# Four of sixteen input products of a state-space scan made by GpSimd from rows of B spread over the partitions

### What is the reference?

```python
Bm = x_dbl[..., DT_RANK:DT_RANK + D_STATE]
Cm = x_dbl[..., DT_RANK + D_STATE:]
A = -jnp.exp(A_log)
def step(h, inp):
    dt_t, B_t, C_t, u_t = inp
    dA = jnp.exp(dt_t[:, :, None] * A)
    h = dA * h + dt_t[:, :, None] * B_t[:, None, :] * u_t[:, :, None]
    y = jnp.einsum('bdn,bn->bd', h, C_t)
    return (h, y)
```

### What was edited?

For states 6, 9, 12 and 14 GpSimd makes the product dt u B, in SBUF, ahead of the read-out three states earlier. The rows of B come from a copy in HBM: ScalarE copies 64 rows of the projection from PSUM to `xf`, one transfer writes them to `rows_b`, queued between the hi and the mid stack transfers, and four transfers, queued behind the lo ones, spread one row per chunk over 32 partitions each. For these states TensorE selects no B, VectorE makes no product, and ScalarE writes the decay into the free PSUM banks, once the scan two states earlier is done; the scan takes its decays from PSUM and its inputs from SBUF. Some semaphores are merged, with the counts adapted.

```diff
+        BY_POOL, LEAD = (6, 9, 12, 14), 3
+        xf = sb2("xf", [2 * 32, T])
+        bs = sb2("bs", [P, 2, T])
+        bu = sb2("bu", [P, 2, T])
+        def by_dve(n):
+            return n + 1 - sum(g <= n for g in BY_POOL)
...
-                if 3 < n + 2 < NS:
+                if 3 < n + 2 < NS and n + 2 not in BY_POOL:
                     b_select(eng, n + 2)
...
         def decay(eng, n):
+            if n in BY_POOL:
+                eng.wait_ge(scan_done, n - 1)
+                S.activation(banks(b_bank(n)), dt[:, :], ACT.Exp, scale=An[:, n:n + 1]).then_inc(da_done, 1)
+                return
...
             eng.wait_ge(xd_ps, HALVES)
+            S.activation(xf[:, :], PS[0:2 * 32, 2:4, :].rearrange("p k n -> p (k n)"), ACT.Copy).then_inc(xf_ready, 1)
             S.activation(xhi[:, :], banks(2), ACT.Copy).then_inc(hi_ready, 1)
...
-                if n + 3 < NS:
+                if n + 2 in BY_POOL:
+                    decay(eng, n + 2)
+                if n + 3 < NS and n + 3 not in BY_POOL:
                     decay(eng, n + 3)
...
-            eng.wait_ge(bu_done, n + 1)
+            if n in BY_POOL:
+                j = BY_POOL.index(n)
+                eng.wait_ge(bu_pool, j + 1)
+                decays, inputs = banks(b_bank(n)), bu[:, j % 2, :]
+            else:
+                eng.wait_ge(bu_done, by_dve(n))
+                decays, inputs = da[:, n % RING, :], banks(b_bank(n))
...
+        def pool_product(eng, j):
+            eng.wait_ge(bs_in[j % 2], 16 * (j // 2 + 1))
+            if j >= 2:
+                eng.wait_ge(scan_done, BY_POOL[j - 2] + 1)
+            G.tensor_tensor(bu[:, j % 2, :], dtu[:, :], bs[:, j % 2, :], ALU.mult).then_inc(bu_pool, 1)
...
             for n in range(1, NS):
-                products(eng, n)
+                if n not in BY_POOL:
+                    products(eng, n)
                 scan(eng, n)
...
             for n in range(NS - 1):
+                if n + LEAD in BY_POOL:
+                    pool_product(eng, BY_POOL.index(n + LEAD))
                 read_out(eng, n)
...
+            def spread_b(j):
+                n = BY_POOL[j]
+                if j >= 2:
+                    eng.wait_ge(bu_pool, j - 1)
+                row = rows_b.rearrange("(k q n) t -> k q n t", k=2, n=N8)[n // N8, :, n % N8, :]
+                eng.dma_start(bs[:, j % 2, :], row.unsqueeze(1).broadcast_to([Q, DI, T])).then_inc(bs_in[j % 2], 16)
             for p, ready in enumerate((hi_ready, mid_ready, xlo_ready)):
+                if p == 1:
+                    eng.wait_ge(xf_ready, 1)
+                    eng.dma_start(rows_b, xf[:, :]).then_inc(xf_out, 16)
...
+            eng.wait_ge(xf_out, 16)
+            for j in range(len(BY_POOL)):
+                spread_b(j)
```

More of the change, by code:

```diff
@@ L195, in program @@
 def program(nc, inp, out):
+    rows_b = nc.dram_tensor("rows_b", (64, T), F32, kind="Internal").ap()
     ctx = ExitStack()
@@ L1357, in program @@
         xo_ready = sem("xo_ready")
[L1358 to L1361, removed]
+        lc_ps = sem("lc_ps")
+        lsq_ready = sem("lsq_ready")
+        lv_ps = sem("lv_ps")
+        lr_ready = sem("lr_ready")
         lo_ready = sem("lo_ready")
@@ L1386, in program @@
         cs_ready = sem("cs_ready")
+        xf_ready = sem("xf_ready")
+        xf_out = sem("xf_out")
+        bs_in = [sem(f"bs_in{i}") for i in range(2)]
+        bu_pool = sem("bu_pool")
         bu_done = sem("bu_done")
@@ L1398, in program @@
         mix_ready = sem("mix_ready")
-        rot_ready = sem("rot_ready")
-        wpjc_ps = sem("wpjc_ps")
         pjb_ps = sem("pjb_ps")
@@ L1430, in norm0_pe @@
             eng.wait_ge(xg_ready[2], 1)
-            E.matmul(PS[:, BK_CEN[0], 0:PAD + SIDE], K["centre"], xgo[:, LATE:], start=True, stop=True).then_inc(lc_ps[0], 1)
+            E.matmul(PS[:, BK_CEN[0], 0:PAD + SIDE], K["centre"], xgo[:, LATE:], start=True, stop=True).then_inc(lc_ps, 1)
             eng.wait_ge(xg_ready[2], 2)
@@ L1436, in norm0_pe @@
             E.matmul(PS[:, BK_CEN[1], PAD:SIDE], K["centre"], xgo[:, 0:LATE], start=True, stop=True,
-                     skip_group_check=True).then_inc(lc_ps[0], 1)
+                     skip_group_check=True).then_inc(lc_ps, 1)
             eng.wait_ge(wpjc_ready, 1)
             for s in range(2):
-                eng.wait_ge(lsq_ready[0], s + 1)
+                eng.wait_ge(lsq_ready, s + 1)
                 n = IN_CP[s].stop - IN_CP[s].start
-                E.matmul(PS[:, BK_VAR[s], 0:n], K["chavg"], csq[:, IN_CP[s]], start=True, stop=True).then_inc(lv_ps[0], 1)
+                E.matmul(PS[:, BK_VAR[s], 0:n], K["chavg"], csq[:, IN_CP[s]], start=True, stop=True).then_inc(lv_ps, 1)
         def norm0_act(eng):
             for s in range(2):
-                eng.wait_ge(lc_ps[0], s + 1)
+                eng.wait_ge(lc_ps, s + 1)
                 n = IN_CP[s].stop - IN_CP[s].start
-                S.activation(csq[:, IN_CP[s]], PS[:, BK_CEN[s], 0:n], ACT.Square).then_inc(lsq_ready[0], 1)
+                S.activation(csq[:, IN_CP[s]], PS[:, BK_CEN[s], 0:n], ACT.Square).then_inc(lsq_ready, 1)
             for s in range(2):
-                eng.wait_ge(lv_ps[0], s + 1)
+                eng.wait_ge(lv_ps, s + 1)
                 n = IN_CP[s].stop - IN_CP[s].start
                 act_link(eng, S.activation(crs[:, IN_CP[s]], PS[:, BK_VAR[s], 0:n], ACT.Ln, bias=K["eps"]))
-                S.activation(crs[:, IN_CP[s]], crs[:, IN_CP[s]], ACT.Exp, scale=-0.5).then_inc(lr_ready[0], 1)
+                S.activation(crs[:, IN_CP[s]], crs[:, IN_CP[s]], ACT.Exp, scale=-0.5).then_inc(lr_ready, 1)
         def taken_off(part, ready):
@@ L1464, in norm1_act @@
             for s in range(2):
-                eng.wait_ge(lc_ps[1], s + 1)
-                S.activation(lsq[:, 1, COLS[s]], PS[:, BK_LC[s], 0:SPAN // 2], ACT.Square).then_inc(lsq_ready[1], 1)
+                eng.wait_ge(lc_ps, HALVES + s + 1)
+                S.activation(lsq[:, 1, COLS[s]], PS[:, BK_LC[s], 0:SPAN // 2], ACT.Square).then_inc(lsq_ready, 1)
             for s in range(2):
-                eng.wait_ge(lv_ps[1], s + 1)
+                eng.wait_ge(lv_ps, HALVES + s + 1)
                 act_link(eng, S.activation(lrs[:, 1, COLS[s]], PS[:, BK_LV[s], 0:SPAN // 2], ACT.Ln, bias=K["eps"]))
-                S.activation(lrs[:, 1, COLS[s]], lrs[:, 1, COLS[s]], ACT.Exp, scale=-0.5).then_inc(lr_ready[1], 1)
+                S.activation(lrs[:, 1, COLS[s]], lrs[:, 1, COLS[s]], ACT.Exp, scale=-0.5).then_inc(lr_ready, 1)
         def pre_pe(eng, s):
@@ L1486, in b_select @@
                 eng.wait_ge(scan_done, n - 1)
-            if n >= B_DIRECT and (n % N8 == 0 or n == B_DIRECT):
+            if n == B_DIRECT or n == N8:
                 eng.wait_ge(stacked[B_STACK + n // N8], 16 * PARTS)
@@ L1549, in l2_pe @@
             E.matmul(PS[:, 6, 0:1], wpj0[:, :, :], nb[:, :], start=True, stop=True).then_inc(pjb_ps, 1)
-            E.matmul(PS[:, 5, 0:P], K["centre"], wpj[:, :, :], start=True, stop=True).then_inc(wpjc_ps, 1)
+            E.matmul(PS[:, 5, 0:P], K["centre"], wpj[:, :, :], start=True, stop=True).then_inc(pjb_ps, 1)
             keep_warm(7, BK_Y)
@@ L1616, in l2_pe @@
             for s in range(2):
-                eng.wait_ge(rot_ready, s + 1)
-                shaped(K["centre"], BK_LC, rot, s, True).then_inc(lc_ps[1], 1)
+                eng.wait_ge(mix_ready, 2 + s + 1)
+                shaped(K["centre"], BK_LC, rot, s, True).then_inc(lc_ps, 1)
             for s in range(2):
-                eng.wait_ge(lsq_ready[1], s + 1)
+                eng.wait_ge(lsq_ready, HALVES + s + 1)
                 E.matmul(PS[:, BK_LV[s], 0:SPAN // 2], K["chavg"], lsq[:, 1, COLS[s]], start=True,
-                         stop=True).then_inc(lv_ps[1], 1)
+                         stop=True).then_inc(lv_ps, 1)
                 shaped(wpjc[:, :], BK_PJ, mix, s, False)
@@ L1695, in products @@
         def products(eng, n):
-            eng.wait_ge(b_full, n + 1)
+            eng.wait_ge(b_full, by_dve(n))
             V.tensor_tensor(banks(b_bank(n)), dtu[:, :], banks(b_bank(n)), ALU.mult).then_inc(bu_done, 1)
@@ L1702, in scan @@
             eng.wait_ge(da_done, n + 1)
-            eng.wait_ge(bu_done, n + 1)
+            if n in BY_POOL:
[5 more added lines that the diff above has]
+                decays, inputs = da[:, n % RING, :], banks(b_bank(n))
             if n >= RING:
                 eng.wait_ge(hc_done, n - RING + 1)
-            V.tensor_tensor_scan(hS[:, n % RING, :], da[:, n % RING, :], banks(b_bank(n)), 0.0,
-                                 ALU.mult, ALU.add).then_inc(scan_done, 1)
+            V.tensor_tensor_scan(hS[:, n % RING, :], decays, inputs, 0.0, ALU.mult, ALU.add).then_inc(scan_done, 1)
+        def pool_product(eng, j):
[3 more added lines that the diff above has]
+            G.tensor_tensor(bu[:, j % 2, :], dtu[:, :], bs[:, j % 2, :], ALU.mult).then_inc(bu_pool, 1)
         def read_out(eng, n):
@@ L1732, in l2_dve @@
```

(11 more changed lines are left out.)

### What did one profiled run look like?

The page is one execution under the profiler, slowest core; times in us unless marked ns, Lnnn a source line. Parts: engine busy times, 40 slices in busy tenths (PEclk is TensorE's granted clock), DMA queues, the critical chain, the costliest instruction groups (busy, mean ns, idle before and its releaser), DMA issues. The chain is left out here.

```text
span 195.7 us, 2885 instructions; the slowest of 8 cores (193.5 to 195.7 us)
## 1 busy us (share of the span) xinstructions
PE 163.9 (84%) x1085; PEld 78.6 (40%) x1089; DVE 149.4 (76%) x234; ACT 101.6 (52%) x165; POOL 88.1 (45%) x59
## 2 busy tenths in 40 slices
PE   0889996999999979989999979867465576999992
PEld 0255542222122114676366432643242334437480
DVE  0578299699999999957633699999999999953700
ACT  2003877689844163342056898875755746604110
POOL 2000019999999209602005604776757667500000
PEclk9999999999999999999999999999999999999998
DMA  5992001710555000000120024000000000000002
GB/s 154 251 313 92 0 0 27 164 30 0 111 107 107 3 0 0 3 0 2 11 100 0 0 51 98 17 0 0 0 0 0 0 3 2 0 0 0 0 0 57
DMA packets 2894, 8.33 MB, mean 43 GB/s; under 512 B 512, under 2 KB 1024, under 8 KB 2560
## 3 DMA queue, kind: packets, MB, share of 16 engines
q1 hardware_dynamic: 2720, 8.01, 16.3%
q10 hardware_dynamic: 160, 0.13, 0.3%
HBM read 4.47 MB, written 0.26 MB: 24 GB/s over the span
## 5 line engine op out<-in xcount | busy, mean ns | idle before, releaser
L1716 POOL TENSOR_TENSOR hc<-hS,cs 128x1024 f32<-128x1024 f32 (+1 forms) x17 | 35.6, 2097 | 23.0 <-ACT cs L1638 10.5
L696 POOL TENSOR_TENSOR ue<-eT,vT 128x1024 f32<-128x1024 f32 x16 | 31.1, 1984 | 27.0 <-DVE ue L986 27.0
L1706 DVE TENSOR_TENSOR_SCAN hS<-da,PS 128x1024 f32<-128x1024 f32 x16 | 36.6, 2286 | 1.5
L889 PE MATMUL PS<-ue,taps 128*32 128x512 f32 x256 | 30.8, 598 | 3.2 <-issue 3.2
L1513 PE MATMUL PS<-cst,hc 128*128 128x128 f32 x104 | 14.2, 278 | 15.5 <-POOL hc L1716 15.5
L1638 ACT ACTIVATE cs<-PS 128x1024 f32<-128x1024 f32 x15 | 15.4, 1024 | 14.4 <-PE PS L1507 14.4
L958 DVE TENSOR_TENSOR on<-PS,rdT 128x1024 f32<-128x1024 f32 x16 | 19.4, 1215 | 2.6 <-issue 1.3
L968 DVE STREAM_TRANSPOSE oTs<-on 128x1024 f32<-128x1024 f32 x16 | 19.9, 1245 | 0.5
L1513 PEld LDWEIGHTS PS<-cst,hc 128*128 128x128 f32 x104 | 11.2, 140 | 21.4 <-POOL hc L1716 21.4
L1698 DVE TENSOR_TENSOR PS<-dtu,PS 128x1024 f32<-128x1024 f32 x16 | 19.3, 1208 | 0.0
L1631 ACT ACTIVATE da<-dt,An 128x1024 f32<-128x1024 f32 x16 | 18.3, 1142 | 0.0
(11 more groups left out here) (315 smaller groups left out, 278.0 us busy)
## 6 DMA issues: line engine op xcount, KB each, us to landing
ue<-ue SPq DMA_DIRECT2D x5, 512.0 KB, 4.2
x<-in_x SPq DMA_DIRECT2D x4, 512.0 KB, 7.6
cst<-in_consts SPq DMA_DIRECT2D x1, 512.0 KB, 10.8
rope<-in_rope SPq DMA_DIRECT2D x1, 512.0 KB, 4.3
pb<-in_pack_b SPq DMA_DIRECT2D x1, 414.0 KB, 10.3
sel<-in_select SPq DMA_DIRECT2D x1, 288.0 KB, 11.0
taps<-in_band SPq DMA_DIRECT2D x1, 256.0 KB, 9.4
stack<-xhi SPq DMA_DIRECT2D x4, 64.0 KB, 2.0
```

The costliest lines, as they stand in the source:

```text
L696: G.tensor_tensor(*weighted(s, hh), ALU.mult).then_inc(u_pool, 1)
L889: ins = E.matmul(PS[32 * c:32 * c + 32, bank + r, :], taps[:, hh * HH + c, r, :], ue[:, at:at + 2, hh * HH + c, :], start=True, stop=True, ...
L1706: V.tensor_tensor_scan(hS[:, n % RING, :], da[:, n % RING, :], banks(b_bank(n)), 0.0, ALU.mult, ALU.add).then_inc(scan_done, 1)
L1716: G.tensor_tensor(hc[:, n % HC_RING, a], hS[:, n % RING, a], cs[:, n % CS_RING, a], ALU.mult).then_inc(hc_done, 1)
```

### What were the times without the change?

| what | before |
|---|---|
| median of 3 runs, us | 198.43 (197.76 to 199.19) |
| profiled execution, its own time, us | 197.51 |
| its span on the slowest core (core 4), us | 195.7 |
| busy: PE / DVE / ACT / POOL, us | 163.9 / 149.4 / 101.6 / 88.1 |
| first scan starts, last read-out on VectorE starts, us | 116.07, 170.99 |
| between 130 and 160 us: DVE / ACT / POOL / PE busy, us | 29.20 / 18.45 / 20.19 / 17.57 |
| mean granted clock of TensorE, core 4 | 0.995 |

### What did the forecast say?

VectorE bounds the loop before, GpSimd after: 124.8 + 33.2 + 9.4 = 167.4, plus 2 us of waits, 169.4 us against 170.0. VectorE's 4.8 us saving is partly given back and the end stays: 198.5 us, range 196.0 to 200.6.

### Faster or slower?

Slower: a run takes 3.7% more time than it did.

The changed kernel takes 205.83 us (median of 5 runs, 204.72 to 206.02) against 198.63 us before (197.76 to 200.84, 5 runs): a ratio of 1.0366, interval 1.0305 to 1.0428. It is slower, by more than the predicted range held.

A forecast was written before the change was run, and what follows sets the result against it.

The forecast's parts named there:

- GpSimd's sum: GpSimd from the read-out of state 1: start 124.8, read-out stretch 33.2, products 9.4, waits 2, ending at 169.4 us against 170.0.
- 2 us of waits for copies of C: On GpSimd: an estimated 2 us more, as TensorE selects those copies only behind the sum of the read-out before.
- the place of the other transfers in the queue: One more issue, about 0.6 us, ahead of xmid and xlo; with ScalarE's extra copy GpSimd's stretch starts some 1.3 us later.
- TensorE's terms: At the loop's end: transposition back, sums of 13 and 14 and selection of 15 in order, 6.8 us from 165.1 to 171.9.
- late selections of B: On TensorE for states 10, 13 and 15: held up by GpSimd's lateness, so VectorE gives back 2 to 3 us.
- the transposition of the sum at the end: On TensorE at the loop's end: begun about 0.3 us later, leaving the end where it was.
- VectorE was the limit before: In the scan loop before the change: sixteen scans of 2.29 us and fifteen products of 1.21 us, almost without a gap.
- the removal of four products: On VectorE in the scan loop: four products of 1.21 us taken off, 4.8 us.
- GpSimd becomes the limit: In the scan loop after the change: GpSimd's work ends at 169.4 us against 170.0 before.
- The order of TensorE's last sums gives the end: At the loop's end: last sums and selection stand in order, 6.8 us, and leave the end where it was.
- The rival on the slow side: Lateness passes through TensorE's order more than once, last sum 2.5 us later, 201.0 us; slower by over 1% had chance 0.18.

### Why was the prediction wrong?

The forecast was no change, 198.5 us in a range of 196.0 to 200.6; measured were 205.83 us. The main cause of the slowdown is the first transfer of spread rows, which ran at a DMA share of 0.25 and kept GpSimd waiting (3.4 us on the slowest core, 2.1 to 3.4 us on the eight), together with TensorE's half clock around the waits that GpSimd's lateness made. With other rows spread early and filler matmuls in TensorE's waits the kernel took 199.02 us, ratio 1.0030 (0.9999 to 1.0060), and its scan loop 57.0 us on the median core, as before the change (56.98), against 63.3 us with the change.

- **The step that failed first: GpSimd's sum had no term for the arrival of the rows of B.** It added read-outs, products and 2 us of waits for copies of C, and ended GpSimd's work at 169.4 us, where it had ended at 170.0; on the slowest core it ended at 176.7. The prediction priced the place of the other transfers in the queue and took the spread rows as there when GpSimd came for them. They weren't: issued at 123.5 us, the first reached GpSimd at 133.5, where GpSimd was free at 130.1. The rope table, of the same 512 KB, took 4.3 us from issue to landing. While the spreads run, the trace shows a DMA share of 0.25, and with each spread made by four transfers of one row to 32 partitions it rose to 0.8, GpSimd did not wait, and the kernel took 202.01 us, ratio 1.0148. In the change the outer dimension of the source is the four chunks. The Trainium skill's page "DMA: Bandwidth & Descriptors", in "Why a DMA increments its semaphore by 16 and not by 1" (How many engines), says that the slowest dimension longer than one sets how many of the 16 engines a transfer uses, the largest number up to 16 that divides it in source and target: 4 for this source, 16 for one row given to 32 partitions. The trace's shares of 0.25 and 0.8 agree with that rule.
- **The second step that failed: TensorE's terms went in at full clock.** Before the change TensorE waited at most 1.44 us for a read-out, and the clock stayed up. With the change, around waits of up to 6.1 us, the granted clock stood at about 0.5 of 2.4 GHz, its lower level of 1.2 GHz: a sum took 1.97 us instead of 1.09, a selection 1.06 instead of 0.60. Both stand on a ring: GpSimd's read-out needs a copy of C, the selection for that copy stands behind TensorE's sum of an earlier read-out, and VectorE's product stands behind the same sums. So the 2 us that the prediction gave to waits for copies of C were 4.3 to 6.3 us on the eight cores, 6.0 on the slowest; with the 3.4 us for the transfer that accounts for GpSimd's end. With the fillers alone, and the transfer as late, three cores kept the full clock: these waits were 2.0 us there, and the loop was longer than before by 2.3 to 2.75 us, GpSimd's wait for the transfer and no more. With early rows but no fillers the loop took 59.9 us, with both 57.0, so the clock is worth 2.9 us even without the late transfer. No term for a slow clock was in the sum, and the range to the slow side, 200.6 us, had room for neither failed step. That the clock has two levels is also what the Trainium skill's page "TensorE: Matmul & The Clock Gate", in "What's actually happening", states.
- **What followed from the two.** VectorE was to give back 2 to 3 us before late selections of B and gave back 9.6 us; the transposition of the sum at the end was to begin 0.3 us later and began 7.75 us later, so the end did not stay where it was.
- **What held.** VectorE was the limit before, and the removal of four products saved it 4.8 us: with GpSimd's products left out, its last read-out came 50.1 us after the first scan instead of 54.9. GpSimd becomes the limit: with the transfers early and the clock up it is busy 29.19 of 30 us, and it waits 2.1 us for copies of C. The return before late selections of B was 2.3 us there. The order of TensorE's last sums gives the end: the transposition back began 49.3 us after the first scan, 49.1 before the change, and the gate multiplication 57.0 us after it, in both. So the sum fits a kernel whose transfers come in time and whose TensorE keeps its clock.
- **The rival on the slow side.** It was named as lateness that passes through TensorE's order more than once, 201.0 us. The path was right (VectorE waited 9.6 us for selections that stood behind held-up sums), but the first lateness came from a transfer, and a slow clock came on top. Order alone is not the cause: with the selections put one sum earlier the kernel took 207.14 us.

Two things stay open. Not tried was the kernel with both mends on the true rows of B; early and chunked spreads gave the same time (202.21 and 202.01 us), but the run with both mends read other rows. And no run shows which of TensorE's waits bring the clock down: on the slowest core of the change, of two sums that each waited 2.66 us, one took 1.97 us and the other 1.09.

### What carries over to other kernels?

A product handed to an engine with time to spare is not free: count the helper's whole chain, its data included, over the stretch (here 33.2 us of read-outs and 9.4 us of products in a stretch of 46.5 us, and 10 us from the issue of the first transfer to its use), and follow who waits for the helper; an engine that works in program order passes the delay to everyone behind it. Price a broadcast transfer by the DMA share in its stretch (1.0 is all 16 DMA engines busy), and give it another form where that stands low: here four transfers of one row to 32 partitions raised it from 0.25 to 0.8. When a change makes TensorE's waits longer, work out a second sum with TensorE's work at half speed (here 1.97 us for a sum of 1.09), and look at the granted clock by stretch before anything else.

### What did the runs show of the hardware?

- A GpSimd multiplication of 128 x 1024 f32 took 2.34 to 2.36 us with VectorE busy beside it, against 1.21 us for VectorE's from PSUM; a VectorE scan took 2.26 us with its decays in PSUM and inputs in SBUF, 2.29 us the other way round.
- Twenty filler matmuls that ended 2.5 us before the next sum did not keep the clock up on the slowest core (that sum took 1.90 us); with the transfers early, nine there and some in most later waits did (1.00 in each stretch of the loop on the slowest core, though 0.86 between 160 and 172 us on three others).
- Rows read from HBM, each spread over 32 partitions and four of them filling 128, moved at 68 to 84 GB/s between 126 and 132 us as one transfer, and at 125 to 240 GB/s between 126 and 130 us as four.
